# Two wide attentions that gather, normalise and turn their own input between their steps, written out without loops

## The chip, the cores and the metric

The kernel runs on one core of a Trainium2 chip. The metric is device time in microseconds (us) of one execution; the kernel before took 8126.01 us in the median of 3 runs (8116.94 to 8130.43).

## The reference

The computation is a stack of four layers on `x` (64 samples x 128 tokens x 128 channels, float32). Each layer adds a gated cross-attention to a context (64 x 120 x 96) and then a gated mixture of experts. What matters here is this part, with `_layernorm` without scale or shift:

```python
x = x + jnp.tanh(g_xattn[2]) * _L2_xattn_ref(_layernorm(x, axis=-1), ctx_768, ...)
x = x + jnp.tanh(g_ffn[2]) * _L2_ffn_ref(_layernorm(x, axis=-1), ...)
x = x + jnp.tanh(g_xattn[3]) * _L3_xattn_ref(_layernorm(x, axis=-1), ctx_768, ...)

def _L2_xattn_ref(x, context, Wq, Wk, Wv, Wo, bo):      # L3 has the same form
    q, k, v = x @ Wq, context @ Wk, context @ Wv         # 16 heads of 64
    attn = softmax(einsum('bqhd,bkhd->bhqk', q, k) * scale, axis=-1)
    return einsum('bhqk,bkhd->bqhd', attn, v).reshape(B, Nq, h * dh) @ Wo + bo
```

`_L2_ffn_ref` sends every token to the two best of 8 experts and adds the two answers, each times its share.

## The kernel before

`build` calls one stage after the other. Each stage is a block of instructions for each engine, written in the order in which that engine is to run them; the engines meet at semaphores, and all of them meet at the end of a block. TensorE, VectorE, ScalarE, GpSimd (POOL) and the DMA queue of SP run beside each other.

The state `x_all` stays in SBUF: 128 tokens on the partitions, 64 samples of 128 channels. A group is four samples (`TG`), and there are 16 groups (`G`). `nx_all` and `nxT_all` hold the normalised rows and their transposes.

`normalise_and_turn` is the block ahead of an attention: VectorE takes the statistics of all samples (`bn_stats`), a few small operations make variance and mean, ScalarE takes the square root, VectorE and ScalarE write the normalised rows into `nx_all`, TensorE turns them, and ScalarE and VectorE copy the transposes into `nxT_all`.

`wide_attention` is called twice, for the third layer (I call that call the third attention) and for the fourth (the fourth attention). A step `n` is one group and one pair of heads: 16 groups times 8 pairs (`E`) make 128 steps; in this text e is the pair of a step, n mod 8. It is software-pipelined: in step n TensorE does `scores(n+1)`, `turn(n)` (the probabilities), the projections of q and k of step n+2, `outputs(n)`, `project_out(n-1)` and the projection of v of step n+2. VectorE does `top(n+1)` (the maximum), `invert(n+1)` (sum, reciprocal and scaling, for two heads) and `take_oT(n)`; ScalarE does `fetch(n)` (two copies of turned probabilities), `exps(n+1)`, `take_q`, `take_k` and `take_v` of step n+2. GpSimd copies each group's transposed rows and context into `xT` and `kv`. `run` writes out the first 16 steps, a hardware loop of six rounds of 16 steps, and the last 16 steps.

`sorted_experts` is the block ahead of the fourth attention's normalisation. It answers tokens in blocks of 512 and stores the answers in DRAM (`answered_in_order`). At its end GpSimd issues 128 indirect DMAs, each fetching one answer for the 128 tokens of a sample (`se_answers`), and VectorE multiplies each by its share and adds it to `x_all`.

The bodies of the functions that the change touches:

Of the kernel before, what the change touches and what calls it, by code (L numbers as in the profile page):

```python
# [47 lines left out]
    slots_marked slots_looked_up tokens_found table_ready table_copied  # L48
""".split()
FROM_DMA = ("dma_landed", "dma_stored", "taps_landed_0", "taps_landed_1", "rows_kept", "weights_in", "tables_in", "queue_landed_0",  # L50
            "queue_landed_1", "queue_landed_2", "queue_landed_3", "answers_stored_0", "answers_stored_1",
            "answers_stored_2", "answers_landed_0", "answers_landed_1", "answers_landed_2", "answers_landed_3")
FROM_POOL_DMA = ("queue_landed_0", "queue_landed_1", "queue_landed_2", "queue_landed_3", "answers_landed_0",
                 "answers_landed_1", "answers_landed_2", "answers_landed_3")
# [83 lines left out]
def queue_arrays(k, ctx):  # L138

    k.slot = k.sb("slot", [P, 2, B], I32, ctx=ctx)  # L140
    k.share = k.sb("share", [P, 2, B], ctx=ctx)
# [782 lines left out]
def wide_attention(k, scale, weights, gate_col):  # L924
# [4 lines left out]
    R = G  # L929
    SS, ST, SO, SY, SQ, SK = 0, 2, 4, 5, 6, 7  # L930
    with ExitStack() as ctx:
# [11 lines left out]
        oT = k.sb("wa_oT", [P, 2, TG * P], ctx=ctx)  # L943

        loaded = k.sig("dma_landed", 2)
        ready = k.sig("x_ready", 1, R)
        q_ps, k_ps, v_ps = (k.sig(f"{n}_made", E, R) for n in "qkv")
        q_in, k_in, v_in = (k.sig(f"{n}_in_sbuf", E, R) for n in "qkv")
        s_ps, mx, ex = k.sig("scores_made", E, R), k.sig("max_found", 2 * E, R), k.sig("exp_done", 2 * E, R)
        summed, rc = k.sig("probs_summed", 2 * E, R), k.sig("sums_inverted", 2 * E, R)  # L950
        scaled = k.sig("probs_scaled", 2 * E, R)
        t_ps, t_in = k.sig("probs_turned", 2 * E, R), k.sig("probsT_in_sbuf", 2 * E, R)
        pv = k.sig("outputs_made", E, R)
        ot_in = k.sig("outputsT_in_sbuf", E, R)
        y_ps = k.sig("y_made", E, R)
        added = k.sig("y_added", 1, R)

        def run(start, body, end):

            def go(eng):  # L960
                start()
                body(0, True, False)
                with eng.Fori(1, G // 2 - 1) as i:
                    body(2 * i, False, False)
                body(G - 2, False, True)
                end()
            return go

        def steps(first, last):
            for n in range(2 * E):  # L970
                yield n, n > 0 or not first, n + 1 < 2 * E or not last, n + 2 < 2 * E or not last

        with nc.Block() as block:
# [5 lines left out]
            @block.gpsimd  # L979
            def _(pool):  # L980
                def copy(g, u):
                    pool.tensor_copy(xT[:, u], k.nxT_all[:, ds(g * (TG * P), TG * P)])  # L982
                    pool.tensor_copy(kv[0:CK, u], k.ctxT[:, ds(g * (TG * nk), TG * nk)]).then_inc(ready.sem, 1)

                def start():
                    copy(0, 0)
                    copy(1, 1)

                def body(r0, first, last):
                    for n, before, after, due in steps(first, last):  # L990
                        if n % E == E - 2 and not last:
                            pool.wait_ge(v_ps.sem, v_ps.upto(E * (n // E + 1), r0))
                            copy(r0 + (n // E + 2), n // E)

                run(start, body, lambda: None)(pool)

            @block.tensor
            def _(pe):
                def project_q(n, r0):
                    e = n % E  # L1000
# [142 lines left out]
            def _(dve):  # L1143
# [40 lines left out]
                def end():  # L1184
                    add(2 * E - 1, G - 2)
# [1991 lines left out]
```

## Time and profile before

| what | us |
|---|---|
| median of 3 runs | 8126.01 (8116.94 to 8130.43) |
| profiled execution: its own time | 8128.25 |
| profiled execution: span of the trace | 8126.4 |
| third attention: statistics of its input begin | 5169.02 |
| third attention: first scores | 5215.82 |
| third attention: last addition to `x_all` begins | 6124.70 |
| sorted experts: first indirect DMA for an answer | 6486.71 |
| statistics of the fourth attention's input begin | 6650.57 |
| fourth attention: first scores | 6697.52 |
| fourth attention: last addition to `x_all` begins | 7611.38 |

The profile is of one execution. Times in its rows count from the first instruction of the span. A row of the order in time has the start, the time that the instructions took, the engine, the line of the kernel, the operation, output<-input, shape and count; in brackets stands the idle time of that engine just before and what ended it. PE is TensorE's matrix product and PEld its weight load, DVE is VectorE, ACT is ScalarE, POOL is GpSimd, SP issues DMAs. `ps` is PSUM.

### The profile page before, as it was taken

What the parts mean: (1) busy time and instruction counts of PE and PEld (TensorE: products, weight loads), DVE (VectorE), ACT (ScalarE), POOL (GpSimd) and SP (SyncE); (2) the same over time, 40 slices, a digit from 0 to 9 for tenths busy, and PEclk for the clock granted to TensorE, in tenths of its full rate; (3) what the DMA queues carried; (4) which work ended last, traced back from release to release, by engine and by line L of the source; (5) the groups of instructions that cost most, each with busy time, mean ns of one, the idle gap of its engine ahead of it and who ended that gap; (6) DMA issues with size and microseconds to landing.
All of it is one profiled execution on the core that took longest, in us unless ns stands there. A gap on an engine that the chain in (4) does not pass through costs nothing. (4 is left out here: it accounts for less than half of the span.)

```text
span 8126.4 us, 194582 instructions
## 1 busy us (share of the span) xinstructions
PE 6399.4 (79%) x72740; PEld 4318.7 (53%) x72740; DVE 5501.0 (68%) x13061; ACT 3661.3 (45%) x7506; POOL 1886.5 (23%) x3828
## 2 busy tenths in 40 slices
PE   1886899999999999982435558899996919999692
PEld 0443455566555666551334334577774607777472
DVE  6776676767766777678994458766667636666742
ACT  1333355555555555553332231466663316666420
POOL 0220233333333333322110310000002550000046
PEclk9887899999999999995666778899997959999796
DMA  1000000000000000000001000000002310000132
GB/s 39 1 0 1 17 3 3 2 3 2 3 3 2 2 3 2 3 2 8 0 0 42 4 1 5 11 2 2 2 2 70 77 48 2 2 2 2 53 95 83
DMA packets 93157, 122.81 MB, mean 15 GB/s; under 512 B 16211, under 2 KB 61782, under 8 KB 91958
## 3 DMA queue, kind: packets, MB, share of 16 engines
q1 hardware_dynamic: 75030, 75.68, 2.9%
q0 software_dynamic: 17280, 35.42, 1.8%
q8 instruction: 582, 9.54, 0.5%
q14 instruction: 265, 2.17, 0.1%
HBM read 72.39 MB, written 38.80 MB: 14 GB/s over the span
## 5 line engine op out<-in xcount | busy, mean ns | idle before, releaser
L824 DVE TENSOR_REDUCE ga_max<-ps 128x8 f32<-128x1024 f32 (+1 forms) x1152 | 1348.4, 1212 | 286.4 <-PE ps L622 278.3
L767 ACT ACTIVATE nx_all<-ps 128x1024 f32<-128x1024 f32 (+1 forms) x1152 | 1123.4, 1021 | 612.9 <-PE ps L655 606.8
L843 DVE TENSOR_TENSOR ga_turned<-ps,cols 128x512 bf16<-128x512 bf16 x576 | 398.4, 692 | 606.4 <-PE ps L629 606.4
L622 PE MATMUL ps<-ga_k,nx_all 32*128 32x128 f32 (+1 forms) x18432 | 703.9, 291 | 67.9 <-issue 46.6
L622 PEld LDWEIGHTS ps<-ga_k,nx_all 32*128 32x128 f32 x18432 | 593.7, 193 | 163.8 <-issue 127.0
L644 PE MATMUL ps<-nx_all,ga_k 32*128 32x512 f32 (+1 forms) x4608 | 676.3, 657 | 4.2 <-DVE ga_max L824 3.3
L549 POOL TENSOR_TENSOR nx_all<-ga_q,cols 128x512 f32<-128x512 f32 x576 | 586.5, 1039 | 318.3 <-ACT ga_q L774 318.3
L676 PE MATMUL ps<-nx_all,ga_v 128*18 128x128 f32 (+1 forms) x18432 | 647.9, 284 | 6.9 <-ACT nx_all L767 5.2
L761 ACT COPY ga_raw<-ps 128x256 f32<-128x256 f32 x576 | 214.7, 373 | 971.2 <-PE ps L684 969.0
L1155 DVE TENSOR_REDUCE wa_sums<-wa_p 128x4 f32<-128x480 f32 x512 | 332.3, 649 | 378.6 <-ACT wa_p L1098 378.6
L1098 ACT ACTIVATE wa_p<-ps,wa_max 128x120 f32<-128x120 f32 x2048 | 547.4, 395 | 0.0
L566 POOL TENSOR_TENSOR ga_parts<-ga_max,ones 128x16 bf16<-128x16 f32 x576 | 127.2, 221 | 1745.2 <-DVE ga_max L824 1471.2
L676 PEld LDWEIGHTS ps<-nx_all,ga_v 128*18 128x18 f32 (+1 forms) x18432 | 472.9, 101 | 88.1 <-issue 10.5
L364 PE MATMUL ps<-ident,nx_all 128*128 128x128 f32 x512 | 104.1, 361 | 492.3 <-ACT nx_all L399 486.4
L982 POOL COPY wa_xT<-nxT_all 128x512 f32 (+1 forms) x32 | 19.9, 623 | 1972.6 <-PE ps L1017 1579.3
L1147 DVE TENSOR_REDUCE wa_max<-ps 128x4 f32<-128x480 f32 x512 | 312.8, 653 | 209.7 <-PE ps L1028 209.6
L1106 ACT COPY wa_pT<-ps 120x512 f32<-120x512 f32 x512 | 276.1, 589 | 338.3 <-PE ps L1037 338.3
L364 PEld LDWEIGHTS ps<-ident,nx_all 128*128 128x128 f32 x512 | 78.1, 185 | 530.0 <-ACT nx_all L399 392.5
L1159 DVE TENSOR_TENSOR wa_p<-wa_p,wa_sums 128x480 f32<-128x480 f32 x512 | 336.7, 658 | 19.1 <-DVE wa_sums L1157 1.7
L1028 PE MATMUL ps<-wa_k,wa_q 64*128 64x120 f32 x4096 | 303.0, 289 | 34.2 <-issue 28.0
L1047 PEld LDWEIGHTS ps<-wa_pT,wa_v 120*64 120x64 f32 x4096 | 218.3, 136 | 182.8 <-issue 179.1
L655 PE MATMUL ps<-ga_turned,ga_ones 32*128 32x512 bf16 (+1 forms) x2304 | 257.0, 379 | 73.4 <-DVE ps L838 73.4
(435 smaller groups left out, 13313.7 us busy)
## 6 DMA issues: line engine op xcount, KB each, us to landing
answered_in_order<-nx_all SPq DMA_DIRECT2D x39, 256.0 KB, 2.0
cv_h<-conv_rows SPq DMA_DIRECT2D x8, 1024.0 KB, 5.9
kept_rows<-nx_all SPq DMA_DIRECT2D x2, 4096.0 KB, 17.3
answered<-nx_all SPq DMA_DIRECT2D x32, 256.0 KB, 2.1
answered_early<-nx_all SPq DMA_DIRECT2D x28, 256.0 KB, 2.6
wa_w<-in_a_w SPq DMA_DIRECT2D x2, 2048.0 KB
nxT_all<-in_m_w SPq DMA_DIRECT2D x2, 2048.0 KB, 19.0
out<-x_all SPq DMA_DIRECT2D x8, 512.0 KB, 3.2
```

The source lines that it names most:

```text
L549: done = pool.tensor_tensor(qm[:, e % 2, j, :], q_sb[:, :], bc(k.cols[:, 4 + j:5 + j], [P, TG * P]), ALU.mult)
L622: mm = pe.matmul(k.ps[:, SS + rg, j * nk:(j + 1) * nk], qm[rows, e % 2, j, t * P:(t + 1) * P], k_sb[rows, e % 2, t * nk:(t + 1) * nk], sta ...
L644: mm = pe.matmul(half_bank(rg), k_sb[rows, e % 2, t * nk:(t + 1) * nk], qm[rows, e % 2, :, t * P:(t + 1) * P], start=True, stop=bool(clip))
L676: mm = pe.matmul(k.ps[32 * j:32 * j + HC, SO, half * P:(half + 1) * P], v[0:nk, at:at + HC], pT[0:nk, s % 2, 8 * half + 4 * n + j, :], sta ...
L767: act.activation(pT[0:nk, s % 2, 8 * half:8 * half + 8, :].rearrange("p h n -> p (h n)"), k.ps[0:nk, at:at + 2, :].rearrange("p a n -> p ( ...
L824: dve.tensor_reduce(negmax[:, s % 2, 8 * half:8 * half + 8].rearrange("p (a h) -> p a h", a=2), k.ps[:, SS + 2 * half:SS + 2 * half + 2, 0 ...
L843: dve.tensor_tensor(turned[:, s % 2, :, :], bc(k.ps[:, SO, 256:320].bitcast(BF).unsqueeze(1), [P, 4, P]), bc(k.cols[:, 8:12].unsqueeze(2), ...
L1028: mm = pe.matmul(k.ps[:, SS + h, t * nk:(t + 1) * nk], q_sb[rows, n % 2, t * P:(t + 1) * P], k_sb[rows, n % 2, t * nk:(t + 1) * nk], start ...
L1098: done = act.activation(probs[:, n % 2, h, t, :], k.ps[:, SS + h, t * nk:(t + 1) * nk], ACT.Exp, bias=negmax[:, h, t:t + 1])
L1147: dve.tensor_reduce(negmax[:, h], k.ps[:, SS + h, 0:TG * nk].rearrange("p (t n) -> p t n", n=nk), X, ALU.max, negate=True).then_inc(mx.sem, 1)
L1155: dve.tensor_reduce(a, p, X, ALU.add).then_inc(summed.sem, 1)
L1159: dve.tensor_tensor(p, p, bc(a.unsqueeze(2), [P, TG, nk]), ALU.mult).then_inc(scaled.sem, 1)
```

## The change

`wide_attention` no longer needs `normalise_and_turn` ahead of it, nor the gather at the end of `sorted_experts`. Both are done inside it, a group at a time, between the steps of earlier groups, and all 128 steps are written out. `join` adds one answer to a group's rows, `statistics` makes mean and variance, `root` the square root, `invert_roots` its reciprocal, `stage` the normalised rows, `turn_rows` and `take_rows` the transposes.

```diff
-def wide_attention(k, scale, weights, gate_col):
+def wide_attention(k, scale, weights, gate_col, answered=None):
...
+    RING = 6
+    BATCHES = ((0, 1), (1, 2), (2, 4), (4, 8), (8, 16))
+    STATS_AT = {2: ((1,), 1), 10: ((2, 3), 2), 18: ((4,), 0), 19: ((5,), 0), 20: ((6,), 0), 21: ((7,), 3),
+                **{26 + g: ((g,), 4 if g == 15 else 0) for g in range(8, 16)}}
+    INVERTED_AT = {3: 1, 11: 2, 22: 3, 42: 4}
+    JOINED_AT = {0: (1, 0), 1: (1, 1), **{2 + 2 * g + i: (g, i) for g in range(2, G) for i in range(2)}}
...
+                def pick(g):
+                    if g >= RING:
+                        pool.wait_ge(joined.sem, joined.upto(g - RING + 1))
+                    for i in range(2):
+                        for t in range(TG):
+                            s = TG * g + t
+                            pool.indirect_dma_start(answers[:, g % RING, i, t, :], None, answered,
...
+                copy(0)
+                copy(1)
+                if answered:
+                    for stored, n in k.stored:
+                        pool.wait_ge(stored.sem, n)
+                    for g in range(RING):
+                        pick(g)
+                for g in range(2, G):
+                    copy(g)
+                    if answered and g < 5:
+                        for a in range(4 * g - 2, min(4 * g + 2, G)):
+                            pick(a)
...
+                pe.wait_ge(loaded.sem, loaded.upto(2))
+                for n in range(2):
+                    project_k(n)
+                    project_v(n)
+                pe.wait_ge(k_in.sem, k_in.upto(2))
+                turn_rows(0)
+                for n in range(2):
+                    if n:
+                        pe.wait_ge(q_in.sem, q_in.upto(n))
+                    project_q(n)
+                scores(0)
+                for n in range(N):
+                    if n + 1 < N:
+                        scores(n + 1)
+                    if n % E == E - 3 and n // E + 1 < G:
+                        turn_rows(n // E + 1)
+                    turn(n)
...
+                for n in range(N):
+                    fetch(n)
+                    if n + 1 < N:
+                        exps(n + 1)
+                    if n + 2 < N:
+                        take_q(n + 2)
+                        take_k(n + 2)
+                        take_v(n + 2)
+                    if n in STATS_AT and STATS_AT[n][1]:
+                        root(STATS_AT[n][1])
...
+                if answered:
+                    join(0, 0)
+                    join(0, 1)
+                statistics((0,), 0, True)
+                invert_roots(0)
+                stage(0)
+                take_rows(0)
+                top(0)
+                invert(0)
+                for n in range(N):
+                    g, e = divmod(n, E)
+                    if n + 1 < N:
+                        top(n + 1)
+                    if e == E - 3 and g + 1 < G:
+                        take_rows(g + 1)
+                    if e == 1 and g:
+                        add(n - 2)
+                    if n + 1 < N:
+                        invert(n + 1)
+                    take_oT(n)
+                    if answered and n in JOINED_AT:
+                        join(*JOINED_AT[n])
+                    if n in STATS_AT:
+                        statistics(STATS_AT[n][0], STATS_AT[n][1], STATS_AT[n][1] > 0)
+                    if n in INVERTED_AT:
+                        invert_roots(INVERTED_AT[n])
+                    if e == E - 4 and g + 1 < G:
+                        stage(g + 1)
+                add(N - 1)
...
         if 5 in stages:
-            normalise_and_turn(k)
             wide_attention(k, 64 ** -0.5, att("a2"), tgc[2])
...
         if 7 in stages:
-            normalise_and_turn(k)
-            wide_attention(k, 64 ** -0.5, att("a3"), tgc[3])
+            wide_attention(k, 64 ** -0.5, att("a3"), tgc[3], k.answered if 6 in stages else None)
```

The order of instructions shows what this does to three queues. GpSimd before, from the sorted experts to the fourth attention (L1795 fetches the experts' rows, L1805 the answers, L982 and L983 copy a group's transposed rows and its context):

```order
L1795 DMA se_rows<-kept_rows,se_token 128x128 x156
L1805 DMA se_answers<-answered_in_order,slot 128x128 x128
L1780 UNCONDITIONAL_BRANCH
L979 UNCONDITIONAL_BRANCH
L982 COPY wa_xT<-nxT_all 128x512
L983 COPY wa_kv<-ctxT 96x480
```

GpSimd now, from the same place (L996 is `pick`, into `nx_all`; L988 copies a group's context):

```order
L983 UNCONDITIONAL_BRANCH
L988 COPY wa_kv<-ctxT 96x480 x2
L996 DMA nx_all<-answered_in_order,slot 128x128 x48
L988 COPY wa_kv<-ctxT 96x480
L996 DMA nx_all<-answered_in_order,slot 128x128 x32
L988 COPY wa_kv<-ctxT 96x480
```

The 128 fetches of answers stand inside the attention's block, the first 48 ahead of the third group's context, and the copies of transposed rows are gone.

VectorE before, the end of one step of an attention and the beginning of the next (L1159 ends `invert`, L1164 is `take_oT`, L1147 `top`):

```order
L1159 TENSOR_TENSOR wa_p<-wa_p,wa_sums 128x480
L1164 COPY wa_oT<-ps 128x512
L1147 TENSOR_REDUCE wa_max<-ps 128x4 x2
L1155 TENSOR_REDUCE wa_sums<-wa_p 128x4
L1157 RECIPROCAL wa_sums<-wa_sums 128x4
```

VectorE now, the end of step 12 of the fourth attention and the beginning of step 13 (L1194 ends `invert`, L1199 is `take_oT`, L1210 `join`, L1243 `stage`, L1182 `top`, L1251 `take_rows`):

```order
L1194 TENSOR_TENSOR wa_p<-wa_p,wa_sums 128x480
L1199 COPY wa_oT<-ps 128x512
L1210 SCALAR_TENSOR_TENSOR x_all<-nx_all,share,x_all 128x128 x4
L1243 TENSOR_SCALAR nx_all<-x_all,wa_mean,wa_rstd 128x128 x4
L1182 TENSOR_REDUCE wa_max<-ps 128x4 x2
L1251 COPY wa_xT<-ps 128x512
L1190 TENSOR_REDUCE wa_sums<-wa_p 128x4
```

Four additions and four normalisations stand between `take_oT` and the next `top`, and the copy of the turned rows behind that `top`.

ScalarE before, around the end of a step (L1121 is `take_v`, L1106 `fetch`, L1098 `exps`, L1111 `take_q`):

```order
L1116 COPY wa_k<-ps 128x480
L1121 COPY wa_v<-ps 120x512
L1106 COPY wa_pT<-ps 120x512 x2
L1098 ACTIVATE wa_p<-ps,wa_max 128x120 x8
L1111 ACTIVATE wa_q<-ps 128x512
```

ScalarE now, at the end of step 2 (L1155 is `take_v`, L1124 `root`, L1140 `fetch`, L1132 `exps`, L1145 `take_q`):

```order
L1150 COPY wa_k<-ps 128x480
L1155 COPY wa_v<-ps 120x512
L1124 ACT_TABLE_LOAD
L1124 ACTIVATE wa_rstd<-wa_var,cols 128x4
L1140 COPY wa_pT<-ps 120x512 x2
L1132 ACT_TABLE_LOAD
L1132 ACTIVATE wa_p<-ps,wa_max 128x120 x8
L1145 ACTIVATE wa_q<-ps 128x512
```

A square root and two loads of function tables stand between two steps; this recurs after steps 10, 21 and 41.

## Rows read from the trace of the kernel before

**Rows 1.** Busy time by engine, third attention: us, then busy us, then granted clock.

```profile
5215.82:6124.00 908.18, 887.88 (x7685) 669.85 (x7685) 612.86 (x1167) 591.01 (x1660) 16.28 (x28) 0.99 0.01 2
```

**Rows 2.** Order in time, one step of the third attention, lines left out.

```profile
5236.88 1.09 PE L1037 MATMUL ps<-ident,wa_p 128*120 128x128 f32 x8
...
5238.53 2.14 ACT L1098 ACTIVATE wa_p<-ps,wa_max 128x120 f32<-128x120 f32 x8
...
5240.49 0.67 ACT L1111 ACTIVATE wa_q<-ps 128x512 f32<-128x512 f32 x1
...
5241.59 1.04 PE L1017 MATMUL ps<-wa_w,wa_kv 96*120 96x128 f32 x8
...
5242.56 1.16 PE L1028 MATMUL ps<-wa_k,wa_q 64*128 64x120 f32 x16
5242.64 0.68 DVE L1164 COPY wa_oT<-ps 128x512 f32<-128x512 f32 x1
5242.66 0.59 ACT L1121 COPY wa_v<-ps 120x512 f32<-120x512 f32 x1 [1.06 <-PE ps L1017]
...
5243.64 1.09 PE L1037 MATMUL ps<-ident,wa_p 128*120 128x128 f32 x8
5243.76 1.22 DVE L1147 TENSOR_REDUCE wa_max<-ps 128x4 f32<-128x480 f32 x2 [0.44 <-PE ps L1028]
5244.33 1.07 ACT L1106 COPY wa_pT<-ps 120x512 f32<-120x512 f32 x2 [1.08 <-PE ps L1037]
```

**Rows 3.** Order in time: one return of the loop, then sums of steps 16, 32, 112.

```profile
5560.79 2.07 PE L1028 MATMUL ps<-wa_k,wa_q 64*128 64x120 f32 x16 [3.02 <-issue]
...
6810.17 0.65 DVE L1155 TENSOR_REDUCE wa_sums<-wa_p 128x4 f32<-128x480 f32 x1 [1.48 <-ACT wa_p L1098]
...
6920.50 0.65 DVE L1155 TENSOR_REDUCE wa_sums<-wa_p 128x4 f32<-128x480 f32 x1 [1.55 <-ACT wa_p L1098]
...
7500.43 0.65 DVE L1155 TENSOR_REDUCE wa_sums<-wa_p 128x4 f32<-128x480 f32 x1 [1.55 <-ACT wa_p L1098]
```

**Rows 4.** Order in time: normalisation ahead of the third attention, and its start.

```profile
5169.02 4.74 DVE L288 BATCH_NORM_STATS2 nt_stats<-x_all 128x6 f32<-128x128 f32 x24 [0.32 <-PEq L1301]
...
5174.48 0.20 DVE L294 TENSOR_TENSOR nt_var<-nt_var,nt_stats 128x24 f32<-128x24 f32 x1
...
5174.72 0.31 ACT L381 ACTIVATE nt_rstd<-nt_var,cols 128x24 f32<-128x24 f32 x1 [4.45 <-DVE nt_var L294]
...
5178.97 1.12 PE L364 MATMUL ps<-ident,nx_all 128*128 128x128 f32 x4 [0.43 <-ACT nx_all L399]
...
5185.97 10.35 DVE L315 TENSOR_SCALAR nx_all<-x_all,nt_mean,nt_rstd 128x128 f32<-128x128 f32 x40
...
5198.98 0.39 SPq L976 DMA_DIRECT2D wa_w<-in_a_w  x1
...
5207.33 2.08 PE L1004 MATMUL ps<-wa_xT,wa_w 128*128 128x512 f32 x2 [10.31 <-DMA wa_orow<-in_a_rows]
...
5215.82 1.16 PE L1028 MATMUL ps<-wa_k,wa_q 64*128 64x120 f32 x16
...
5216.53 1.28 ACT L1098 ACT_TABLE_LOAD   x1
```

**Rows 5.** Order in time: sorted experts' gather, and the fourth attention's first scores.

```profile
6486.71 0.94 POOL L1805 DMA_INDIRECT se_answers<-answered_in_order,slot  x1 [21.55 <-DMA answered_in_order<-nx_all]
6487.96 0.94 POOL L1805 DMA_INDIRECT se_answers<-answered_in_order,slot  x1 [0.30 <-issue]
...
6497.97 2.19 DVE L1999 SCALAR_TENSOR_TENSOR x_all<-se_answers,share,x_all 128x128 f32<-128x128 f32 x8 [14.04 <-DMA se_answers<-answered_in_order,slot]
...
6697.52 1.16 PE L1028 MATMUL ps<-wa_k,wa_q 64*128 64x120 f32 x16
```

**Rows 6.** The line that fetches the experts' rows (min/median/max ns), and busy time then.

```profile
L1795 POOL DMA_INDIRECT se_rows<-kept_rows,se_token x156: 940/944/1537, 6217.2 to 6464.2; - x156
...
6200.00:6484.00 284.00, 267.41 (x1422) 190.07 (x1422) 204.06 (x404) 117.42 (x197) 154.58 (x156) 0.94 0.29 72
```

More of the change, by code:

```diff
@@ L943, in wide_attention @@
         oT = k.sb("wa_oT", [P, 2, TG * P], ctx=ctx)
+        stats = k.sb("wa_stats", [P, B, 6], ctx=ctx)
+        mean, var, rstd = (k.sb(f"wa_{n}", [P, B], ctx=ctx) for n in ("mean", "var", "rstd"))
         loaded = k.sig("dma_landed", 2)
[L946 to L967, printed above, removed]
@@ L980, in _ @@
             def _(pool):
[L981 to L993, printed above, removed]
@@ L1121, in take_v @@
                     act.copy(v_sb[0:nk, n % 4, :], k.ps[0:nk, SQ, :]).then_inc(v_in.sem, 1)
-                def start():
-                    for n in range(2):
-                        take_q(n, 0)
-                        take_k(n, 0)
-                        take_v(n, 0)
-                    exps(0, 0)
-                def body(r0, first, last):
-                    for n, before, after, due in steps(first, last):
-                        fetch(n, r0)
-                        if after:
-                            exps(n + 1, r0)
-                        if due:
-                            take_q(n + 2, r0)
-                            take_k(n + 2, r0)
-                            take_v(n + 2, r0)
@@ L1140, in _ @@
-                run(start, body, lambda: None)(act)
+                for n in range(2):
+                    take_k(n)
+                    take_v(n)
+                root(0)
+                for n in range(2):
+                    take_q(n)
+                exps(0)
+                for n in range(N):
+                    fetch(n)
+                    if n + 1 < N:
+                        exps(n + 1)
+                    if n + 2 < N:
+                        take_q(n + 2)
[3 more added lines that the diff above has]
+                        root(STATS_AT[n][1])
@@ new lines, in invert_roots, with stage @@
+                def invert_roots(b):
+                    c = slice(TG * BATCHES[b][0], TG * BATCHES[b][1])
+                    dve.wait_ge(rooted.sem, rooted.upto(b + 1))
+                    link(dve.reciprocal(rstd[:, c], rstd[:, c]))
+                def stage(g):
+                    if g >= 2:
+                        dve.wait_ge(turned.sem, turned.upto(g - 1))
+                    for t in range(TG):
+                        s = TG * g + t
+                        done = dve.tensor_scalar(rows[:, g % 2, t, :], k.x_all[:, s, :], mean[:, s:s + 1],
+                                                 rstd[:, s:s + 1], ALU.subtract, ALU.mult)
+                    done.then_inc(staged.sem, 1)
@@ L1190, in add_gated @@
+                add(N - 1)
+                chain.per = chain.each = link.n
 def add_gated(k, dve, target, g, y, gcur, gate_col, done):
```

280 lines of the change are left out of this document (149 added, 131 removed).

## The prediction

> **What bounds the kernel now.** I read the busy times by stage first, then the order in time of one step, then the places between the stages. Inside an attention TensorE is the bound: busy 887.88 of 908.18 us, against 612.86 for VectorE and 591.01 for ScalarE, at a granted clock of 0.99, nearly all at the upper level of 2.4 GHz [rows 1]. A step takes 6.76 us, from one turning of probabilities at 5236.88 to the next at 5243.64 [rows 2]. In it VectorE ends its copy `take_oT` at 5243.3 and waits 0.44 us for the next scores; ScalarE waits 1.06 us and 1.08 us [rows 2]. So each has some room, but a late link can still hold TensorE, which works in order.
>
> Between stages TensorE does little. The first scores of the third attention come at 5215.82, 46.8 us after the statistics of its input began at 5169.02 [rows 4]. Ahead of the fourth, GpSimd issues an answer's fetch every 1.25 us from 6486.71 on, 128 of them, so about 160 us; scores start at 6697.52 [rows 5]. Third, each return of the hardware loop costs: the scores behind one waited 3.02 us, and 16 of their products then took 2.07 us instead of 1.16 [rows 3, 2], so the clock was at its lower level, 1.2 GHz, after the pause.
>
> All of this is in one execution of 8128.25 us, 2 us above its span and as far above the median of 8126.01; I make the sum against 8128.25.
>
> **Start of the third attention.** The statistics no longer stand ahead of it, and the weights' DMA is issued when the block begins, near 5169.0. TensorE got its weights 8.35 us after the issue (5198.98 to 5207.33) [rows 4], so now at 5177.35. From there the two projections each of q, k and v took 8.49 us before; two of q go out, at 2.08 each [rows 4], and the last copy of v adds 0.6 [rows 2]: 5182.3. The square root now stands behind that copy on ScalarE: table 1.28 and root 0.31 [rows 4]; VectorE's first statistics are long done. Then a reciprocal 0.3, four normalised rows 1.04 (10.35/40) and 0.1 for signals, four turnings 1.12 [rows 4], a copy 0.68 [rows 2], q 2.08 and its copy 0.67, the second q 2.08: scores at 5191.9. Gain 23.9 us.
>
> **Start of the fourth.** The eight fetches of group 0 are the first eight there were before, so their additions can begin at 6497.97, as then [rows 5]; weights and k, v finish before (issue near 6484.6 plus 8.35, 5.0 and the table). From 6497.97: eight additions 2.19 and 0.15 for signals, four statistics 0.8 (4.74/24), four small operations at 0.23 with their gaps, root and reciprocal 0.6, then the same 7.8 us from rows to scores: about 6509.5 against 6697.52. Gain 188.0 us. What covers the other 120 fetches: group g is wanted at step 2g or 2g+2, two steps (13.5 us) per group, and is issued in 8 x 1.25 = 10 us. Fetches wait for ring places, and contexts stand behind them on GpSimd, but group 10's fetches, behind the context of group 3 (free at step 13), land by about step 17 and are wanted at 22. This costs nothing; without that cover, see the first rival.
>
> **No loops.** In the fourth attention 16 steps written out took 110.33 us (6810.17 to 6920.50), five rounds of the loop 579.93 (to 7500.43) [rows 3]. Five returns cost 579.93 - 551.65 = 28.3, 5.7 each: 3.0 of waiting [rows 3] and 2.7 of slow clock. For the third I take 22, between waiting alone (15) and 28.3. Gain 50.3 us.
>
> **Turning a group.** Four more transposes per group on TensorE, a little under half of the eight that take 1.09 us with their tail [rows 2]: 0.46. They also wait: `stage` starts when `take_oT` ends, 5243.3, takes 1.04 plus 0.1, done 5244.45; TensorE stands ready at 5243.64 [rows 2]. Queued behind the wait are the turning of probabilities and all that follows. 0.8 + 0.46 = 1.26 us, 15 times, two attentions: 37.8. At steps 20 and 36 four statistics stand ahead of `stage` (0.8 each), in the fourth attention at steps 12, 20 and 28 a `join` too (1.1): 6.6 more. Lower bound, if the wait vanishes: 15 x 0.46 x 2 = 14. Loss 44.4 us. Other `join` steps make VectorE's `top` 0.75 us late, which `exps` does not feel: it starts behind `fetch`, at 5245.4, and the maximum of the first head is there at 5245.2.
>
> **Square roots.** At step 2 ScalarE, after `take_v` at 5243.25, loads the root's table (to 5244.5). VectorE, from 5243.3, does four statistics and four small operations: 5245.1. Root to 5245.4, `fetch` 1.07 to 5246.5, table of the exponential 1.28 to 5247.8, eight exponentials 2.14 to 5249.9, `take_q` 0.67 to 5250.5. TensorE wants that q for v's projection at 5241.59 + 6.76 = 5248.35: 2.2 us late, and behind it stand all later scores. Step 10 has eight statistics (3.0, in the fourth attention with a `join` 4.2), step 21 2.2 (3.3), step 41 2.3. Loss 9.7 + 12.0 = 21.7 us; lower bound zero, if slack swallows it, upper twice that.
>
> **Clock.** A pause of 3.0 cost 2.7 more at the lower level. Eight root pauses of 2.2 to 4.2 us may do so or not: 0 to 22; middle 11.
>
> Sum: 23.9 + 188.0 + 50.3 - 44.4 - 21.7 - 11 = 185.1 gained; 8128.25 - 185.1 = **7943 us**.
>
> **Rivals.**
> 1. *Fetches starve beside a busy VectorE.* Group 0 is fetched while VectorE rests, the others while it works. If each issue waited out two long VectorE operations (0.7 each, like the 0.68 copy), a fetch would take 2.65 us, a group 21 us; 15 groups 318 us against 33 steps and a start, 237 us: 80 lost, 8023 us. It begins to bite above 1.98 us per fetch. Against it: 156 fetches of experts' rows ran in a stretch with VectorE busy 204 of 284 us, and took 944 ns in the median and 1537 at most [rows 6]. Chance 0.04. The Trainium skill, page "SBUF — State Buffer", section "SBUF: two separate sides", has the rule that speaks for this rival: GpSimd cannot write descriptors while a VectorE operation holds the port that both share, and a DMA of about 620 ns alone took about 3100. By that factor of five on 1.25 us, an estimate, the gather would take 800 us, longer than before, beside an attention of 870. The rows just named do not bear it out.
> 2. *VectorE sets the pace.* Its work in a step is some 4.95 us; a `join` adds 1.1, and where additions do not overlap and signals cost more, it could pass 6.76. One us more in each of 33 steps: 7976. Chance 0.08; this lies in the range.
> 3. *The slacks hold.* Waits for `stage` and the roots are hidden: 44.4 + 21.7 + 11 shrink to about 14: 7880. Chance 0.05.
> 4. *Slower than before: code written out starves TensorE.* 120 instructions of TensorE a step have to be brought in. Should each fresh stretch of code cost what a return costs (3.0 to 5.7), then from 256 steps with one such stop per 2 steps 384 to 730 us are lost: 8330 at least. Half a stop of 1.5 us in each two steps is where the change stops paying (185/128). For it: ten more copies of 16 steps than before. Against it: the first 16 to 32 steps were already written out, at 110.33 us per 16, and show no such stop [rows 3]. Chance 0.03.
> 5. *No change*, if fetches and stalls together eat the 185 us: 0.02.
>
> **How the numbers follow.** Forecast 0.78 for about 7943. Low end: the turning's wait vanishes (30 less) and the clock holds (11 less): 7900; a little of rival 3 takes it to 7895. High end: roots twice (22), clock always (11), starts 10 later: 7986; 7990 holds most of rival 2. A measurement of this kernel tells some 0.2% from no change, 16 us. Faster 0.95, same 0.02, slower 0.03.
>
> **What the new profile would show.** First scores of the third attention some 23 us after its block begins, those of the fourth some 23 us after the first fetch; no pause of 3 us each 16 steps; TensorE waiting for `stage` about 0.8 us in step 5 of each group, for `take_q` 2 to 4 us behind each of four roots; fetches at 1.25 us and no VectorE wait for them after group 0; each attention 920 to 930 us from its first scores to its last addition, 909 and 914 before. I am wrong if a wait recurs in every step, if fetches are wanted before they land, or if ScalarE's roots push more than one step.

## The result, and the profile after

The changed kernel takes **7945.59 us** in the median of 4 runs (7938.69 to 7956.53), the kernel before 8122.03 (8116.94 to 8130.43): a ratio of 0.9783, 95% interval 0.9766 to 0.98. Forecast were 7943 us, range 7895 to 7990. The profiled execution took 7938.69 us, 189.6 less than that of before; the sum made 185.1 of it.

Where this comes from, read off the first `wa_sums` of each step (the line of `invert`, L1155 before, L1190 after; "first sum" and "last sum" below mean that row, and a step lasts from its row to the next step's) and the rows at the stages' ends:

| stretch | before us | after us | difference |
|---|---|---|---|
| start to the third attention's first statistics | 5169.0 | 5167.9 | -1.1 |
| those statistics to its first sum | 50.0 | 29.8 | -20.2 |
| third attention, first sum to last | 898.2 | 905.3 | +7.1 |
| last sum to the first fetch of an answer | 369.5 | 371.5 | +2.0 |
| first fetch to the fourth attention's first sum | 214.0 | 28.0 | -185.9 |
| fourth attention, first sum to last | 903.2 | 912.2 | +9.0 |
| the rest | | | -0.3 |

The start of the third attention, in order of time (start, length, engine, line, operation, then idle time before it and what ended it); it answers to [rows 4]:

```profile
5167.84 0.39 SPq L980 DMA_DIRECT2D wa_w<-in_a_w  x1
...
5167.89 0.87 DVE L1221 BATCH_NORM_STATS2 wa_stats<-x_all 128x6 f32<-128x128 f32 x4 [0.32 <-PEq L1396]
...
5176.26 1.97 PE L1035 MATMUL ps<-wa_kv,wa_w 96*128 96x480 f32 x2 [11.92 <-DMA wa_orow<-in_a_rows]
...
5183.28 0.58 ACT L1155 COPY wa_v<-ps 120x512 f32<-120x512 f32 x1 [1.15 <-PE ps L1045]
5183.88 1.28 ACT L1124 ACT_TABLE_LOAD   x1
...
5187.06 1.09 PE L1018 MATMUL ps<-ident,nx_all 128*128 128x128 f32 x4 [3.82 <-DVE nx_all L1243]
...
5193.70 2.07 PE L1056 MATMUL ps<-wa_k,wa_q 64*128 64x120 f32 x16
```

The weights come 8.42 us after their issue. The first scores stand 25.8 us behind the first statistics, where they stood 46.8 us behind them.

The start of the fourth, in order of time, answers to [rows 5]:

```profile
6474.44 0.96 POOL L996 DMA_INDIRECT nx_all<-answered_in_order,slot  x1 [1.02 <-DMA answered_in_order<-nx_all]
6475.71 0.94 POOL L996 DMA_INDIRECT nx_all<-answered_in_order,slot  x1 [0.30 <-issue]
...
6485.78 2.31 DVE L1210 SCALAR_TENSOR_TENSOR x_all<-nx_all,share,x_all 128x128 f32<-128x128 f32 x8 [14.23 <-DMA nx_all<-answered_in_order,slot]
...
6498.53 2.07 PE L1056 MATMUL ps<-wa_k,wa_q 64*128 64x120 f32 x16
```

From the first fetch to the first scores it is 24.1 us, where it was 210.8. Then the step behind the first root (step 3 of the third attention, 8.95 us), and the turning of a group in step 45 (7.96 us); a quiet step next to them takes 6.76 us as before [rows 2]:

```profile
5222.22 0.86 DVE L1221 BATCH_NORM_STATS2 wa_stats<-x_all 128x6 f32<-128x128 f32 x4
5222.25 1.28 ACT L1124 ACT_TABLE_LOAD   x1
...
5223.91 0.30 ACT L1124 ACTIVATE wa_rstd<-wa_var,cols 128x4 f32<-128x4 f32 x1 [0.38 <-DVE wa_var L1229]
...
5225.18 1.28 ACT L1132 ACT_TABLE_LOAD   x1
...
5229.13 1.14 PE L1045 MATMUL ps<-wa_w,wa_kv 96*120 96x128 f32 x8 [1.64 <-ACT wa_q L1145]
...
5530.84 0.66 PE L1018 MATMUL ps<-ident,nx_all 128*128 128x128 f32 x4 [0.69 <-DVE nx_all L1243]
```

And busy time in two stretches of the fourth attention, up to step 32 and behind it (stretch, length, busy us of TensorE, its weight loads, VectorE, ScalarE, GpSimd, then granted clock, DMA share, GB/s):

```profile
6502.50:6744.35 241.85, 226.84 (x1906) 170.00 (x1908) 195.12 (x467) 155.47 (x423) 106.36 (x110) 0.97 0.12 30
6744.35:7414.63 670.28, 659.97 (x5780) 499.33 (x5780) 482.26 (x973) 441.11 (x1239) 5.83 (x10) 1.00 0.01 1
```

In the second no fetch is left, only the last three joins and the fourth root (at 6820.9); its mean clock is at the upper level (1.00), and the loop's pauses of 3 us [rows 3] are gone.

### The profile page after: what moved, and what is told of

Same layout as the page of the kernel before. It is cut to its first block and busy times, and to the rows that moved or that the text cites. A ratio compares the mean times of both kernels' runs of the same rounds, so it can differ in the third digit from the quotient of the medians.

```text
span 7936.9 us, 190772 instructions
## 1 busy us (share of the span) xinstructions
PE 6381.9 (80%) x72740; PEld 4307.4 (54%) x72740; DVE 5526.4 (70%) x13171; ACT 3648.7 (46%) x7456; POOL 1873.0 (24%) x3796
## 5 line engine op out<-in xcount | busy, mean ns | idle before, releaser
L1190 DVE TENSOR_REDUCE wa_sums<-wa_p 128x4 f32<-128x480 f32 x512 | 332.2, 649 | 353.0 <-ACT wa_p L1132 353.0
L1132 ACT ACTIVATE wa_p<-ps,wa_max 128x120 f32<-128x120 f32 x2048 | 546.0, 394 | 3.0 <-DVE wa_max L1182 2.9
L988 POOL COPY wa_kv<-ctxT 96x480 f32<-96x480 f32 x32 | 18.5, 582 | 1816.5 <-PE ps L1045 1464.9
L1140 ACT COPY wa_pT<-ps 120x512 f32<-120x512 f32 x512 | 275.5, 588 | 322.1 <-PE ps L1065 322.1
L1182 DVE TENSOR_REDUCE wa_max<-ps 128x4 f32<-128x480 f32 x512 | 312.2, 651 | 119.7 <-PE ps L1056 118.8
L1194 DVE TENSOR_TENSOR wa_p<-wa_p,wa_sums 128x480 f32<-128x480 f32 x512 | 336.6, 657 | 17.7
L364 PE MATMUL ps<-ident,nx_all 128*128 128x128 f32 x384 | 79.0, 365 | 293.1 <-ACT nx_all L399 290.4
L1088 PE MATMUL ps<-wa_w,wa_oT 128*128 128x128 f32 x2048 | 296.7, 288 | 0.0
```

Of the source, the lines that this page charges most:

```text
L1132: done = act.activation(probs[:, n % 2, h, t, :], k.ps[:, SS + h, t * nk:(t + 1) * nk], ACT.Exp, bias=negmax[:, h, t:t + 1])
L1182: dve.tensor_reduce(negmax[:, h], k.ps[:, SS + h, 0:TG * nk].rearrange("p (t n) -> p t n", n=nk), X, ALU.max, negate=True).then_inc(mx.sem, 1)
L1190: dve.tensor_reduce(a, p, X, ALU.add).then_inc(summed.sem, 1)
L1194: dve.tensor_tensor(p, p, bc(a.unsqueeze(2), [P, TG, nk]), ALU.mult).then_inc(scaled.sem, 1)
```

## The experiments

Each kernel was timed beside the kernel before, whose medians were 8123.7, 8137.9 and 8125.5 us in the three groups of runs. The code ahead of the third attention is the same in all, yet this stretch takes 5145 to 5179 us in their traces. So an edit worth 10 us is judged by the length of the stage it is in. The changed kernel was profiled a second time (run 9): its attentions then took 907.1 and 917.9 us, the third's start (first statistics to first sum) 27.8. Where a stage is compared with the first of these traces, the difference to the second follows in brackets.

**1. The loops alone.** The kernel before with its steps written out:

```diff
-                body(0, True, False)
-                with eng.Fori(1, G // 2 - 1) as i:
-                    body(2 * i, False, False)
-                body(G - 2, False, True)
+                for r0 in range(0, G, 2):
+                    body(r0, r0 == 0, r0 == G - 2)
```

> This is the kernel before with the two wide attentions written out step by step in place of their loops, and nothing else changed. Theory: what the loops cost is the 6 or so microseconds at each return of the loop that the sums of 16 steps show (about 116 us with a return, 110.33 us without), together 22 us in the third attention and 28.3 us in the fourth as the prediction had it. Then this kernel saves about 50 us: some 8072 us, a ratio of 0.9938. Rival: written-out code starves TensorE of instructions (the prediction's fourth rival); then steps away from the loop's ends grow beyond 6.76 us, and the kernel is no faster than before. Second rival: the returns hid other waits, which reappear; then less than 25 us is saved.

Measured: 8067.06 us, ratio 0.9939 (0.9919 to 0.9959), by the ratio 50 us less. The third attention takes 874.7 us from first sum to last (898.2 before), the fourth 875.2 (903.2): 23.5 and 28.0 saved. The sums at steps 16 and 32 of the fourth, and its busy time (columns as above):

```profile
6765.96 0.65 DVE L1153 TENSOR_REDUCE wa_sums<-wa_p 128x4 f32<-128x480 f32 x1 [1.47 <-ACT wa_p L1096]
...
6876.22 0.65 DVE L1153 TENSOR_REDUCE wa_sums<-wa_p 128x4 f32<-128x480 f32 x1 [1.47 <-ACT wa_p L1096]
```

```profile
6655.81:7531.70 875.89, 874.05 (x7629) 660.11 (x7630) 608.41 (x1158) 585.08 (x1652) 15.95 (x28) 1.00 0.01 1
```

Sixteen steps take 110.26 us, TensorE is busy 874 of 876 us, and the clock is at its upper level. The first theory holds, and the fourth rival of the prediction, that fresh code starves TensorE, is out.

**2. The gather ahead of the fourth attention again**, all else as changed:

```diff
-            wide_attention(k, 64 ** -0.5, att("a3"), tgc[3], k.answered if 6 in stages else None)
+            wide_attention(k, 64 ** -0.5, att("a3"), tgc[3])
```

(and the fetches and additions back at the end of `sorted_experts`).

> This is the changed kernel with the gather of the answers put back into the stage ahead of the fourth attention, in one piece as before; normalising between the steps, the written-out steps and the early start stay in both attentions. Theory: the start of the fourth attention gains because the fetches (163.5 us from the first fetch to the last addition before) stand no longer ahead of its first scores. From the first fetch to the first scores it should then take about 163.5 + 26 = 190 us against 24.1 us in the changed kernel; the joins leave no trace in the steps, the roots of the fourth attention stay. So about 165 us is lost less some 5 us of the joins: about 8105 us, a ratio to the kernel before of 0.998. Rival: the gain at the start of the fourth attention comes mostly from normalising between the steps, and the fetches would have been hidden in part by the loads of the attention's own start; then this kernel is at or below 8060 us.

Measured: 8094.25 us, ratio 0.9965 (0.9954 to 0.9976). Its trace is 157.6 us longer than the changed kernel's. In order of time:

```profile
6472.61 0.94 POOL L1900 DMA_INDIRECT se_answers<-answered_in_order,slot  x1 [21.69 <-DMA answered_in_order<-nx_all]
...
6633.92 2.19 DVE L2094 SCALAR_TENSOR_TENSOR x_all<-se_answers,share,x_all 128x128 f32<-128x128 f32 x8 [7.81 <-DMA se_answers<-answered_in_order,slot]
...
6662.01 2.07 PE L1056 MATMUL ps<-wa_k,wa_q 64*128 64x120 f32 x16
```

From first fetch to first scores 189.4 us against 24.1, as the first theory had it. So of the 186.7 us gained there 165.3 are the gather, which stood whole on the path, and 21.4 (210.8 less 189.4) the normalising with the new order of the start. The attention's steps take 906.2 us, 5.9 (11.6) less, which is the price of the joins with what the clock did beside them.

**3. Normalised rows a step earlier.**

```diff
-                    if e == E - 4 and g + 1 < G:
+                    if e == E - 5 and g + 1 < G:
                         stage(g + 1)
```

> This is the changed kernel with the normalised rows of the next group made one step earlier (behind step 3 of a group's eight rather than behind step 4). Theory: of the 1.20 us that a group's turning adds to a step, about 0.46 us is TensorE's own work and 0.8 us is its wait for VectorE's normalised rows (15 and 16 waits of about 1 us, 14.9 us in the third and 19.3 us in the fourth attention); a step more of lead takes that wait away: 30 times 0.8, and about 2 us of longer waits, some 26 us less, about 7919 us, a ratio to before of 0.975. The step at which a group is turned should fall from 7.96 to about 7.2 us. Rival: VectorE has no room, and what it is spared at one step it owes at the one before; then the step in front grows by as much, and the time stays at 7945 us.

Measured: 7909.87 us, ratio 0.9744 (0.9725 to 0.9762). The attentions take 892.1 and 900.2 us, together 25.1 (32.6) less. The step that turns a group takes 7.20 us in place of 7.96. Of the waits of TensorE in the third attention (who waits, for what, us in all, times, longest), those for the rows lead in the changed kernel:

```profile
PE ps L1018 <- DVE nx_all L1243: 11.1, 14, 1.5
PE ps L1045 <- ACT wa_q L1145: 6.4, 4, 1.7
```

With the rows earlier that line is gone there, and the next is as it was:

```profile
PE ps L1045 <- ACT wa_q L1145: 6.0, 4, 1.7
```

And a turning of this kernel, in order of time, stands without a wait where one of the changed kernel waited 0.69 us:

```profile
5519.90 0.66 PE L1018 MATMUL ps<-ident,nx_all 128*128 128x128 f32 x4
```

So of 1.20 us a turning is 0.44 of TensorE's own work and 0.76 of waiting, and VectorE has the room in most steps. Where statistics or a join stand beside the rows it has less, as the rival said: in the fourth attention steps 20 and 28 grow from 7.19 and 6.76 to 8.22 and 7.45, though 21 and 29 fall by more (2.7 and 2.2).

**4. No square root**, hence no table:

```diff
-                    act.activation(rstd[:, s], var[:, s], ACT.Sqrt, bias=k.cols[:, 0:1],
+                    act.activation(rstd[:, s], var[:, s], ACT.Identity, bias=k.cols[:, 0:1],
```

> This is the changed kernel with the square root of ScalarE replaced by the identity function in the wide attentions' normalisation, so that no table of functions has to be loaded; it leaves out the square root, so its numbers differ from the reference's. Theory: a batch of roots costs its step 2.2 to 4.2 us because ScalarE loads the table of the square root and then that of the exponential, 1.28 us each, in front of the exponentials that TensorE waits for. Without tables each of the eight batches between steps should cost 0.5 us or less, and both starts lose a load: 8 times about 2.5 to 3, and 2 times 1.3, some 23 to 27 us less, about 7920 us. Rival: the loss at these steps is ScalarE's wait for VectorE's statistics, ahead of which the root stands in its queue, and the tables are the smaller part; then two tables less are worth no more than 8 us, and steps 3, 11, 22 keep 2 us or more.

Measured: 7915.99 us, ratio 0.975 (0.9732 to 0.9767); by the trace the attentions take 8.6 and 5.2 us less, 13.8 in all (21.3). That is between the theories. (The medians differ by 29.6 us, the two profiled executions by 18.6.) The third's start takes 27.9 us, 1.8 less than in the first trace and no less than in the second. The load is paid there too: from the end of the last copy of v to the turning it is 1.8 us in place of 3.2. But the weights came 9.1 us after their issue, not 8.4 as in the first trace or 8.2 as in the second. The fourth's start is unchanged, 24.0 us. In the third attention steps 3, 11, 22 and 42 shrink by 1.40, 1.41, 1.41 and 1.85 us, one table load each and not two. The root of step 2 shows why:

```profile
5221.12 0.30 ACT L1124 ACTIVATE wa_rstd<-wa_var,cols 128x4 f32<-128x4 f32 x1 [1.69 <-DVE wa_var L1229]
```

Without the load ScalarE waits 1.69 us for the statistics, with it 0.38 (the row shown above): the first load lies beside VectorE's statistics, and only the exponential's, 1.28 us, is paid. What is left in steps 3, 11 and 22 (0.8, 1.6 and 0.9 us) goes with the wait and the root itself, as the rival said.

**5. Root and statistics moved**, with a one-column exponential that brings the table back early:

```diff
-    STATS_AT = {2: ((1,), 1), 10: ((2, 3), 2), 18: ((4,), 0), 19: ((5,), 0), 20: ((6,), 0), 21: ((7,), 3),
+    STATS_AT = {1: ((1,), 1), 9: ((2, 3), 2), 17: ((4,), 0), 18: ((5,), 0), 19: ((6,), 0), 20: ((7,), 3),
...
+    ROOT_AT = {2: 1, 10: 2, 21: 3, 42: 4}
...
                         take_k(n + 2)
+                        if n in ROOT_AT:
+                            root(ROOT_AT[n])
                         take_v(n + 2)
-                    if n in STATS_AT and STATS_AT[n][1]:
-                        root(STATS_AT[n][1])
+                    if n in ROOT_AT:
+                        act.activation(warm[:, ROOT_AT[n]:ROOT_AT[n] + 1], k.cols[:, 1:2], ACT.Exp)
```

> This is the changed kernel with the statistics made one step earlier (behind steps 1, 9, and 17 to 20 rather than 2, 10, and 18 to 21; 41 stays), the root placed between the copies of the keys and of the values of its step, and a one-column exponential behind the values' copy, so that the exponential's table is loaded again ahead of the exponentials that TensorE waits for. What is known: roots and joins add 12.2 us to the third attention's steps and 19.3 us to the fourth's, of which 8.6 and 5.2 us went with the tables when the root was replaced by the identity. Theory: the rest is ScalarE standing at the root until VectorE has the statistics, with the exponentials queued behind; with the statistics ready a step ahead and the reload out of the exponentials' way each batch costs 0.6 us or less, and some 15 us go, about 7931 us, a ratio to before of 0.976. Rival: both loads lie in ScalarE's queue wherever they stand and VectorE's statistics delay the step in which they now are; then at most 5 us go, and steps 2 or 10 grow by what steps 3 and 11 lose.

Measured: 7930.36 us, ratio 0.9748 (0.9727 to 0.977). The attentions take 899.5 and 910.8 us, together 7.1 (14.7) less. Steps 3 and 11 of the third fall from 8.95 and 9.75 to 7.52 and 7.52, but step 21 grows from 8.72 to 10.42. TensorE's wait for rows in that step, first in the changed kernel, then here:

```profile
5355.93 0.66 PE L1018 MATMUL ps<-ident,nx_all 128*128 128x128 f32 x4 [1.45 <-DVE nx_all L1243]
```

```profile
5363.87 0.66 PE L1020 MATMUL ps<-ident,nx_all 128*128 128x128 f32 x4 [2.78 <-DVE nx_all L1247]
```

The last statistics of the batch now stand at step 20 ahead of that step's `stage`. In the fourth attention step 10, which now holds the statistics, grows from 7.81 to 9.60 while step 11 falls from 10.95 to 7.52. So both theories hold, each at its own steps: the early root pays, and moved statistics take part of it back.

**6. The third attention's start in another order**: root and turning first, then q, k, v by turns, ScalarE's copies likewise.

```diff
+                if not answered:
+                    turn_rows(0)
                 pe.wait_ge(loaded.sem, loaded.upto(2))
...
+                    for n in range(2):
+                        project_q(n)
+                        project_k(n)
+                        project_v(n)
```

> This is the changed kernel with another order at the start of the third attention alone: the first batch's root and the turning of the first group come before the first keys and values, and queries, keys and values are projected alternately. Theory: in the changed kernel the turning of the first group waits there behind the keys' and values' projections (7.6 us at the lower of the clock's two levels), the copies and the table of the square root; from the first statistic to the first sum it takes 29.8 us. With the turning ahead the projections overlap ScalarE's copies, and the first sum comes some 9 us earlier, about 7937 us. Rival: the weights of the attention arrive late and set the start; then nothing is gained, or the order costs the few us that the keys and values fill while VectorE makes the statistics.

Measured: 7935.43 us, ratio 0.9746 (0.9729 to 0.9764). In order of time:

```profile
5178.43 0.87 DVE L1236 BATCH_NORM_STATS2 wa_stats<-x_all 128x6 f32<-128x128 f32 x4 [0.33 <-PEq L1411]
...
5181.95 1.11 PE L1018 MATMUL ps<-ident,nx_all 128*128 128x128 f32 x4 [7.08 <-DVE nx_all L1258]
...
5186.72 2.08 PE L1026 MATMUL ps<-wa_xT,wa_w 128*128 128x512 f32 x2 [3.65 <-DMA wa_orow<-in_a_rows]
...
5191.98 1.12 PE L1026 MATMUL ps<-wa_xT,wa_w 128*128 128x512 f32 x2 [0.68 <-ACT wa_v L1163]
...
5198.02 0.65 DVE L1205 TENSOR_REDUCE wa_sums<-wa_p 128x4 f32<-128x480 f32 x1 [0.73 <-ACT wa_p L1140]
```

The first sum stands 19.6 us behind the first statistics, not 29.8: 10.2 (8.2) saved, where 9 were expected. The weights do bound it from here on (3.65 us of waiting for them), as the rival had it, but only behind the turning.

**7. All three edits together.**

> This is the changed kernel with all three: the normalised rows made a step earlier, the roots and statistics moved with the early reload, and the other order at the third attention's start. Theory: the three losses are apart, so the savings add up: 25 us measured for the rows, 15 us expected of the roots, 9 us of the start, about 7897 us, a ratio to before of 0.972. Rival: rows and statistics now want VectorE in the same steps (3, 11, 19), and the sum falls short by 10 us or more.

Measured: 7886.46 us, ratio 0.9697 (0.968 to 0.9713), the best of all in the runs. Start, third and fourth attention are 10.2, 19.8 and 15.2 us shorter, 45.3 (50.9) in all, where 49 were expected; runs 3, 5 and 6 add up to 42.4 (55.5). The savings add up to within 5 us, so the rival's 10 us are not there.

**8. Every fetch twice**, the second into space that nothing reads:

```diff
+                            pool.indirect_dma_start(spare[:, g % RING, i, t, :], None, answered,
+                                                    bass.IndirectOffsetOnAxis(ap=k.slot[:, i, s:s + 1], axis=0)
+                                                    ).then_inc(picked[g % RING].sem, 16)
```

> This is the changed kernel with every fetch of an answer issued twice, the second into space that nothing reads, so that POOL's queue of fetches takes twice as long. It tests how far the cover of the fetches reaches. Theory: a fetch takes about 1.24 us of POOL's time in the gather (163.5 us for 128 and what follows), 8 of them 10 us for a group, and the joins want a group every 14 to 15 us in the first 24 steps; 16 take 20 us for a group, so VectorE waits 10 us longer for the first group and from about the seventh on falls behind by 5 to 6 us a group: 16 groups take 320 us where 24 steps of the kernel as it is take about 190 us. TensorE waits where a group that is normalised isn't there, so between 40 and 100 us are lost, with the steps from 16 to 40 of the fourth attention stretched and every other step as before. Rival: the fetches don't set the pace, because POOL issues the second copy in the shade of the first; then only the first group comes up to 10 us later, about 7956 us.

Measured: 7995.27 us, ratio 0.9826 (0.9804 to 0.9848). VectorE's wait for answers, first in the changed kernel, then here (us in all, times, longest):

```profile
DVE x_all L1210 <- DMA nx_all<-answered_in_order,slot: 14.2, 1, 14.2
```

```profile
DVE x_all L1214 <- DMA nxT_all<-answered_in_order,slot: 59.6, 9, 24.2
```

The first group comes 10 us later, and eight more groups are waited for; steps 16 to 32 of the fourth attention take 158.7 us in place of 120.1, and the attention 957.6 in place of 912.2. This is the theory's pattern: 256 fetches from 6487.1 to 6819.3 us are 1.30 us apart in the mean, 20.8 for a group, more than the joins leave. So the fetches of the changed kernel lie under cover with room, but not with room for twice as many.

**9. The changed kernel again, and rows first.** The last version is that of run 7 with `stage` ahead of the step's join and statistics where it needs no root of the same step:

```diff
+                    ahead = e == E - 5 and g + 1 < G and n not in INVERTED_AT
+                    if ahead:
+                        stage(g + 1)
                     if answered and n in JOINED_AT:
                         join(*JOINED_AT[n])
```

> This is the kernel with all three edits (rows a step earlier, roots moved, the third attention's start), and one more: where a group's normalised rows don't need the root of the same step, VectorE makes them ahead of that step's join and statistics rather than behind them. Theory: what the fourth attention's steps lose more than the third's in the kernel with three edits (896.9 against 885.4 us from first to last sum) is the joins and statistics standing in VectorE's queue ahead of the rows that TensorE waits for, above all at steps 19 to 30; with the rows first 4 to 6 us of these 11.5 us go, about 7882 us. Rival: it is VectorE's sum of work in those steps, or the clock beside it; then what the rows gain the join's step loses, and at most 2 us go.

> This is the changed kernel itself once more, so that it is timed and traced beside the last version. All theories: a ratio to the kernel before of about 0.978, the third attention 905 us from first to last sum, the fourth 912 to 918 us; what differs from the first trace of it is what two executions differ by.

Measured: the changed kernel 7947.16 us, ratio 0.9777 (0.976 to 0.9794), attentions of 907.1 and 917.9 us; rows first 7890.5 us, ratio 0.9709 (0.9689 to 0.9728), attentions of 885.3 and 894.3. Against run 7 the fourth attention is 2.6 us shorter, and one step makes it: step 22, 8.24 us for 11.47. Its busy time (columns as above), in run 7 and here:

```profile
6626.23:6637.71 11.48, 11.44 (x70) 8.29 (x72) 5.85 (x14) 7.70 (x18) 3.31 (x4) 0.70 0.05 13
```

```profile
6620.16:6628.40 8.24, 8.20 (x70) 5.91 (x72) 6.09 (x13) 7.57 (x18) 3.30 (x4) 1.00 0.07 17
```

The same products, at a granted clock of 0.70 there and 1.00 here. Steps 19 to 21 and 28 to 30 agree to 0.01 us. So rows first gain nothing, and the rival holds: in those steps VectorE's work follows without a gap. The fourth attention with rows first, in order of time:

```profile
6665.99 0.68 DVE L1218 COPY wa_oT<-ps 128x512 f32<-128x512 f32 x1
...
6666.59 1.11 DVE L1262 TENSOR_SCALAR nx_all<-x_all,wa_mean,wa_rstd 128x128 f32<-128x128 f32 x4
...
6667.61 1.13 DVE L1229 SCALAR_TENSOR_TENSOR x_all<-nx_all,share,x_all 128x128 f32<-128x128 f32 x4
...
6668.66 1.22 DVE L1201 TENSOR_REDUCE wa_max<-ps 128x4 f32<-128x480 f32 x2
...
6669.35 2.12 ACT L1142 ACTIVATE wa_p<-ps,wa_max 128x120 f32<-128x120 f32 x8 [0.59 <-DVE wa_max L1201]
```

Copy, rows, join and maximum stand end to end, and the exponentials wait 0.59 us for the maximum; at the same step of run 7 they wait 0.60. In either order it is late.

## Why the prediction held, and which of its steps missed

- **Start of the third attention**: 23.9 forecast, 21.0 to the first scores. The step that failed is the 5.0 us for the keys' and values' projections: they and their copies take 7.6 (5176.26 to 5183.86), as TensorE, coming from 12 us of waiting, runs all of them at the lower level in this trace. I had taken the 8.49 us before and subtracted two projections of q at 2.08 each; but one of those had taken 1.13, and half of that stretch lay at the upper level. Granted clock of the stretch before (projections of q, k and v), then after (k and v):

```profile
5207.33:5215.82 8.49, 7.81 (x24) 4.34 (x25) 0.00 (x0) 2.90 (x5) 0.00 (x0) 0.74 0.00 0
```

```profile
5176.20:5183.90 7.70, 6.98 (x20) 4.74 (x20) 0.00 (x0) 2.31 (x5) 0.00 (x0) 0.50 0.00 0
```

  In the second trace the second half runs at the upper level, and scores come 24.1 us behind the statistics: 22.7 gained. From the table to the scores it is 9.8 us; the sum had 9.6.
- **Start of the fourth**: 188.0 forecast, 186.7 to the first scores. The weights, k and v come before the rows, as said. The terms as written end at 6510.4, not 6509.5, a gain of 187.1, which is nearer still. Run 2 parts it in 165 for the gather and 21 for normalising.
- **No loops**: 50.3 forecast, 51.5 in run 1. The 22 that I chose for the third attention is 23.5.
- **Turning a group**: 44.4 forecast. 15 turnings add 1.20 us in each attention (1.26 forecast), statistics ahead of `stage` 0.77 at steps 20 and 36 (0.8), joins 1.2 at 12, 20 and 28 of the fourth (1.1; the forecast's extra terms add up to 6.5, not 6.6): 42.7. Run 3 shows the split of 0.44 and 0.76 on the chip; 0.46 and 0.8 were forecast.
- **Square roots**: 21.7 forecast. Measured in the step behind each root: 2.19, 2.99, 2.28 and 1.85 in the third attention, 2.19, 4.19, 3.46 and 1.85 in the fourth: 21.0. The chain of the prediction, root behind statistics and both tables around it, is the one in the rows; run 4 parts it in one load that is paid, one that is hidden, and the wait.
- **Clock**: 11 forecast, and the most doubtful term. In the first trace of the changed kernel a fall of it, to a mean of 0.77 to 0.79 in the step, stretches steps 4 and 23 of the third attention by 0.7 and 1.3 us, and steps 4 and 12 of the fourth by 1.1 and 1.3: some 4 in all. In its second trace the two attentions take 1.8 and 5.7 us more, and the stretched steps are those in which the clock fell: some 12 in all. So the middle value is what one execution gave, and about a third of it the other.
- Two pieces were in no term: the joins behind steps 18 and 19, beside statistics, make the steps that follow, 19 and 20, 0.6 and 0.4 longer, against the sentence that other joins are not felt; and the stretch between the third attention and the first fetch is 2.0 us longer. Every kernel with written-out steps, run 1 too, shows 371 to 372 us there for 369.5. In run 1 and in both traces of the changed kernel 1.6 us of it stand in eight products of the experts' router, 54 to 61 us behind the last sum: they take 6.7 us where they took 5.1, and in the 6 us from 54 on the granted clock is 0.50, and was 0.75. Why the clock differs stays open.

The sum came within 5 us since these misses are small and of both signs: 3.7 and 2.1 us too much gain at the starts (to the first sum), about 7 too much loss for the clock, 3 or so for turnings, roots and loops. That they nearly cancel is luck in part. The execution of the second trace, with the clock's 12 us, gained 181.1 us and so lies 4 us to the other side of the sum.

**The rivals.** The first, fetches starving beside a busy VectorE, is out: VectorE was busy 195 of the 242 us in which most fetches ran, and a fetch took 980 ns in the mean; VectorE waited once, for the first group. The line of the fetches, by groups:

```profile
L996 POOL DMA_INDIRECT nx_all<-answered_in_order,slot x128 | 125.4, 980 | 39.3 <-issue 38.3 <-DMA answered_in_order<-nx_all 1.0
```

By the Trainium skill, page "SBUF — State Buffer", section "SBUF: two separate sides", GpSimd cannot write descriptors while VectorE runs an operation in a two-port mode, such as a float32 copy from SBUF to SBUF; by its factor of five, an estimate, this fetch would take about 5 us. No run here shows such a stretch: the longest fetch took 1.18 us, in run 8 1.41 us (992 ns in the mean), and which mode VectorE's operations ran in is not shown. Run 8 also shows what the rival would have cost: its break-even of 1.98 us per fetch lies below the doubled fetch's 2.6, which loses 55 us. The second, VectorE setting the pace, holds for a few steps of the fourth attention alone (runs 7 and 9), where most joins keep 6.76 us. The third, hidden waits, is out by run 3; the fourth by run 1. Of the signs named, "920 to 930 us from first scores to last addition" missed for the third attention: 916.7 there (918.3 in the second trace), 925.2 (929.3) in the fourth. The wait for `take_q` missed too: 1.6 us behind each root of the third attention (6.4 in four waits), not 2 to 4.

## What to carry to other kernels

Work that stands whole between two stages and feeds the next one group by group is worth its full length when it is put between the steps of that stage, as long as the queue that fetches needs less per group than the steps give. The price is less the operations that are moved (0.44 of 1.20 us for a turning) than the engines' order: who stands behind the moved one, and whether its input is ready a step ahead. Look for this first (run 3: one step earlier, 25 us), then for table loads that stand in front of urgent work, then for VectorE's sum in the steps where several moved pieces meet.

## What the runs showed of the hardware

- A written-out loop costs nothing that can be seen here: 110.26 us per 16 steps over 256 steps, at a clock of 1.00, where a return of the loop cost 5.7 us in the fourth attention.
- Of two table loads of 1.28 us around a root, one was hidden beside the statistics (a wait of 0.38 us with it, 1.69 without).
- Indirect fetches from GpSimd keep 1.25 us apart in the median beside a VectorE that is busy four fifths of the time. So do twice as many (run 8); their mean of 1.30 takes in the slower ones, up to 1.41 us long, and GpSimd's copies between them.
- The same waits of TensorE went with a lower clock in one execution and not in another: behind a step 11 of 9.75 us in both traces of the changed kernel, step 12 of the third attention ran at 1.00 in the first and at 0.78 in the second. The two differ by 5.7 us in the fourth attention alone, where the granted clock of the first 242 to 248 us is 0.97 in one and, in the row below, 0.94 in the other.

```profile
6504.40:6752.00 247.60, 232.55 (x1906) 175.05 (x1908) 195.47 (x468) 155.55 (x423) 106.72 (x110) 0.94 0.11 30
```
